# A two-layer graph-attention block with a third attention layer: layer 3's weighted sums as three products of rounded halves

## What was changed

Layer 3's sums per graph were 16 float32 matmuls (four target chunks, four source chunks). They become 48 float32r matmuls: rounded weights by rounded features, rounded weights by the features' remainder, the weights' remainder by rounded features. ScalarE rounds the weights (`hi3`) and, with the scaling that it did before, the features; GpSimd makes the weights' remainder (`lesser3`); VectorE makes the features' remainder (`lesser3`) behind the third elu. The last graph keeps float32 sums. `prob3` and `xl3` lose their second buffer, the elu is written over its exponential, and both norms share one output. All of layer 2's normalisation moves to ScalarE (in steps that have a front). VectorE reads the third head's first sums ahead of the last two weights of the fourth head, and makes layer 3's first masked weights behind the peak of layer 1.

```diff
 # ScalarE
+            def hi3(s, c):
+                act.wait_ge(prob_full[2], s.tail.n * NC + (c + 1))
+                nc.scalar.copy(prob3_hi[:, c, :], prob3[:, c, :]).then_inc(hi3_made, 1)
...
             def scale3(s, c):
                 act.wait_ge(rz3_made, s.tail.n * NC + (c + 1))
-                y3 = xl3[s.tail.slot][:, c, 0:DIM]
-                nc.scalar.activation(y3, y3, ACT.Copy, scale=rz3[:, c:c + 1]).then_inc(y3_made, 1)
+                y3 = xl3[:, c, 0:DIM] if s.last else y3_hi[:, c, :]
+                nc.scalar.activation(y3, xl3[:, c, 0:DIM], ACT.Copy, scale=rz3[:, c:c + 1]).then_inc(y3_made, 1)
...
-                if s.tail and not s.last:
-                    for c in range(NC):
-                        scale3(s, c)
                 if s.t == BATCHES:
+                    halves3(s)
                     leaky_out(s.tail, 0)
                 if s.after and s.t != 0:
                     normalise(s.after, 0, norm1, x_in[s.after.slot], range(NC) if s.front else range(NC // 2, NC))
                 if s.front:
                     elu_exp(0, SUMS.use(s, "head0", 1)[0])
+                if s.front and s.tail:
+                    halves3(s)
...
                 if s.front:
-                    elu_turned(s, 0)
+                    turned_whole(s, "elu0", 0, ACT.Identity, minus_one[:])
+                if s.front and s.back:
+                    normalise(s.back, 1, norm2, xb[s.back.third], range(NC // 2))
+                if s.back:
+                    normalise(s.back, 1, norm2, xb[s.back.third], range(NC // 2, NC))
+                if s.front:
+                    turned_hi(s, "elu0", 0, h2T, 0)
                     elu_exp(1, SUMS.use(s, "head1", 1)[0])
                 if s.back:
-                    normalise(s.back, 1, norm2, xb[s.back.third], range(NC // 2, NC))
 # GpSimd, behind the sum of x and the bias, ahead of layer 1's remainders
+            def lesser3(s, c):
+                pool.wait_ge(hi3_made, s.tail.n * NC + (c + 1))
+                nc.gpsimd.tensor_tensor(prob3_lo[:, c, :], prob3[:, c, :], prob3_hi[:, c, :].bitcast(F32), ALU.subtract
+                                        ).then_inc(lo3_made, 1)
...
 # VectorE
+            def lesser3(s, c):
+                dve.wait_ge(y3_made, s.tail.n * NC + (c + 1))
+                nc.vector.scalar_tensor_tensor(out=y3_lo[:, c, :], in0=xl3[:, c, 0:DIM], scalar=rz3[:, c:c + 1],
+                                               in1=y3_hi[:, c, :].bitcast(F32), op0=ALU.mult, op1=ALU.subtract
+                                               ).then_inc(y3_lo_made, 1)
...
                     nc.vector.engine_nop().then_inc(rows_free, 1)
-                    weights3(s, 0)
                 if s.front:
                     peak(s, "1", 0, xl1[:, :, WIDE:WIDE + HEADS], sc1)
                 if s.t == 0:
                     own_edges(s)
                 if s.tail:
+                    weights3(s, 0)
                     weights3(s, 1)
...
+                if s.t == BATCHES:
+                    for c in range(NC):
+                        lesser3(s, c)
...
-                if s.back:
+                if s.back and not s.front:
 
                     dve.wait_ge(rstd_made[1], s.back.n + 1)
                     for c in range(NC // 2):
...
                 if s.front and s.back:
+                    head_out(2, 0, SUMS.use(s, "head2", 0))
                     head_weights(s, 3, range(2, 4))
                     elu_out(s, s.front, 1)
-                    head_out(2, 0, SUMS.use(s, "head2", 0))
                     head_out(2, 1, SUMS.use(s, "head2", 1))
                     elu_out(s, s.front, 2)
+                    if s.tail:
+                        for c in range(NC):
+                            lesser3(s, c)
                     head_out(3, 0, SUMS.use(s, "head3", 0))
 # TensorE
-            def sum3(b, d):
+            def sum3(b, a, p):
...
+                        weight, y = ((prob3_hi, y3_hi), (prob3_hi, y3_lo), (prob3_lo, y3_hi))[p]
+                        last = nc.tensor.matmul(sums_b[k][:, j * DIM:(j + 1) * DIM], weight[:, c, d * P:(d + 1) * P],
+                                                y[:, c, :], start=(p == 0 and j == 0 and c == 0),
+                                                stop=(p == 2 and j == 1 and c == NC - 1))
...
-                if s.late:
-                    sum3(s.late, 1 if s.t == BATCHES else 0)
+                if s.late and s.t != BATCHES:
+                    sum3(s.late, 0, 0)
                 if s.back:
                     peaks(s, s.back, "2", 1, sc2)
-                if s.late:
-                    if s.t != BATCHES:
-                        sum3(s.late, 1)
-                    sum3(s.late, 2)
+                if s.late and s.t != BATCHES:
+                    sum3(s.late, 1, 0)
+                    sum3(s.late, 0, 1)
+                    sum3(s.late, 1, 1)
+                    sum3(s.late, 0, 2)
...
                 if s.late:
-                    sum3(s.late, 3)
+                    sum3(s.late, 1, 2)
```

More of the change, by code:

```diff
@@ L169, in gat_block, with __init__ @@
         class Norm:
-            def __init__(self, name):
+            def __init__(self, name, out):
                 self.halves = sb(f"halves_{name}", [P, NC, 6])
@@ L176, in __init__ @@
                 self.shift = sb(f"shift_{name}", [P, NC])
-                self.out = sb(f"hn_{name}", [P, NC, DIM])
+                self.out = out
                 self.T = [sb(f"hT_{name}_{i}", [P, KC, NODES], F32R) for i in range(2)]
-        norm1, norm2 = Norm("1"), Norm("2")
+        hn = sb("hn", [P, NC, DIM])
+        norm1, norm2 = Norm("1", hn), Norm("2", hn)
         class Scores:
@@ L197, in gat_block @@
         xl2 = sb("xl2", [P, NC, DIM + 2])
-        xl3 = [sb(f"xl3_{s}", [P, NC, DIM + 2]) for s in range(2)]
+        xl3 = sb("xl3", [P, NC, DIM + 2])
+        y3_hi = sb("y3_hi", [P, NC, DIM], F32R)
+        y3_lo = sb("y3_lo", [P, NC, DIM], F32R)
         prob1 = [sb(f"prob1_{s}", [P, NC, NODES]) for s in range(2)]
         prob2 = sb("prob2", [P, NC, NODES])
-        prob3 = [sb(f"prob3_{s}", [P, NC, NODES]) for s in range(2)]
+        prob3 = sb("prob3", [P, NC, NODES])
+        prob3_hi = sb("prob3_hi", [P, NC, NODES], F32R)
+        prob3_lo = sb("prob3_lo", [P, NC, NODES], F32R)
         rz1 = sb("rz1", [P, 2 * HEADS, 2])
@@ L204, in gat_block @@
         ez = [sb(f"ez_{s}", [P, NC, HEAD_DIM]) for s in range(2)]
-        elu = [sb(f"elu_{s}", [P, NC, HEAD_DIM]) for s in range(2)]
         h2T = [sb(f"h2T_{i}", [P, HEADS, NODES], F32R) for i in range(2)]
@@ L208, in gat_block @@
         rz2 = sb("rz2", [P, NC])
-        low_row = sb("low_row", [P, NODES])
+        low_row = prob2[:, 0, :]
         low_col = sb("low_col", [P, NC])
@@ L217, in gat_block @@
                                                           ].rearrange("p (k f) -> p k f", k=KC)
-        w2_whole, w3_whole = xl2[:], xl3[0][:, 0:KC, :]
+        w2_whole, w3_whole = xl2[:], xl3[:, 0:KC, :]
         att_rows = sb("att_rows", [16, P])
@@ L223, in gat_block @@
         att3 = att[:, 2 * HEADS + 4:16].rearrange("p (t k) -> p k t", t=2)
-        w1_turned, w2_turned, w3_turned = prob3[0][:, 0:2, :], prob3[0][:, 2:4, :], prob3[0][:, 0, :]
+        w1_turned, w2_turned, w3_turned = prob3[:, 0:2, :], prob3[:, 2:4, :], prob3[:, 0, :]
         turn_b = [bank(f"turn{i}") for i in range(2)]
@@ L276, in gat_block @@
         y2_made = sem("y2_made")
-        y3_made = sem("y3_made")
+        y3_made, y3_lo_made = sem("y3_made"), sem("y3_lo_made")
+        hi3_made, lo3_made = sem("hi3_made"), sem("lo3_made")
         ez_made = sem("ez_made")
@@ L408, in step @@
                                             ).then_inc(xb_made, 1)
+                if s.tail and not s.last:
+                    for c in range(NC):
+                        lesser3(s, c)
                 if s.after and s.front:
@@ L434, in from_proj @@
                 use, b = PROJ.use(s, name, i)
+                if name == "proj3" and s.tail:
+                    act.wait_ge(y3_lo_made, s.tail.n * NC + (i + 1))
                 act.wait_ge(proj_full, use + 1)
@@ L503, in exps3 @@
                 act.wait_ge(expo_made, s.tail.n * NC + (c + 1))
-                nc.scalar.activation(prob3[s.tail.slot][:, c, :], prob3[s.tail.slot][:, c, :], ACT.Exp, scale=keep[:, c:c + 1]).then_inc(e3_made, 1)
+                nc.scalar.activation(prob3[:, c, :], prob3[:, c, :], ACT.Exp, scale=keep[:, c:c + 1]).then_inc(e3_made, 1)
             def scale3(s, c):
                 act.wait_ge(rz3_made, s.tail.n * NC + (c + 1))
-                y3 = xl3[s.tail.slot][:, c, 0:DIM]
-                nc.scalar.activation(y3, y3, ACT.Copy, scale=rz3[:, c:c + 1]).then_inc(y3_made, 1)
+                y3 = xl3[:, c, 0:DIM] if s.last else y3_hi[:, c, :]
[3 more added lines that the diff above has]
+                nc.scalar.copy(prob3_hi[:, c, :], prob3[:, c, :]).then_inc(hi3_made, 1)
             def proj1(s, c):
@@ L530, in round_w2_w3, with halves3 @@
```

(68 more changed lines are left out.)

## The computation

```python
h = jnp.maximum(_layernorm(x, axis=-1), 0.0)
x = x + _L0_gnn_ref(adj, h, ...)        # layer 1 (4 heads), elu, layer 2
h = jnp.maximum(_layernorm(x, axis=-1), 0.0)
x = x + _L1_gnn_ref(h, L1_gnn_W, L1_gnn_a, adj)

def _L1_gnn_ref(h, W, a, adj):          # layer 3
    Wh = jnp.matmul(h, W)
    s_i, s_j = Wh @ a[:256, 0], Wh @ a[256:, 0]
    e = _leaky(s_i[:, :, None] + s_j[:, None, :])
    e = jnp.where(adj > 0, e, jnp.float32(-9000000000000000.0))
    attention = jax.nn.softmax(e, axis=1)
    h_prime = jnp.einsum('bij,bjf->bif', attention, Wh)
    return _leaky(h_prime)
```

## Where the time went without the edit

| what | value |
|---|---|
| time, median of 3 runs | 900.27 us (897.73 to 901.47) |
| time of the profiled execution | 903.84 us |
| its span | 902.1 us |
| TensorE matmul busy | 849.7 us (94%) |
| VectorE busy | 671.4 us (74%) |
| ScalarE busy | 503.3 us (56%) |
| GpSimd busy | 361.8 us (40%) |
| mean granted TensorE clock | 0.985 |
| chain that ended last | PE 81%, DVE 14%, issue 3% |

### Its profile

One profiled execution on the slowest core, in us unless ns is written; L12 is line 12 of the kernel. 1 busy time (PEld: TensorE's weight loads), 2 busy tenths in 40 slices (PEclk: granted clock), 3 DMA queues, 4 the chain that ended last, 5 costly groups with the idle time before them and its releaser, 6 DMA issues.

```text
span 902.1 us, 17083 instructions
## 1 busy us (share of the span) xinstructions
PE 849.7 (94%) x6367; PEld 804.4 (89%) x6367; DVE 671.4 (74%) x1797; ACT 503.3 (56%) x1138; POOL 361.8 (40%) x375
## 2 busy tenths in 40 slices
PE   8998979999999999999999999999999999999986
PEld 8887979989999998999999999999999999999875
DVE  5747777877878787787887778788777878878633
ACT  3444755566565555656655565665556566563633
POOL 1632424444344444434444443444344344423330
PEclk9999989999999999999999999999999999999998
DMA  6010100111111011111101111100111110000001
GB/s 216 24 48 25 48 24 3 47 48 47 48 48 35 18 44 47 48 48 48 27 21 48 47 48 48 48 25 24 48 48 48 47 48 25 1 2 24 1 24 47
DMA packets 26832, 36.34 MB, mean 40 GB/s; under 512 B 880, under 2 KB 18176, under 8 KB 26752
## 3 DMA queue, kind: packets, MB, share of 16 engines
q1 hardware_dynamic: 26752, 35.27, 11.9%
HBM read 26.88 MB, written 8.39 MB: 39 GB/s over the span
## 4 chain that ended last, share of the span: by engine, by line
PE 81%; DVE 14%; issue 3%; ACT 1%; DMA 1%; POOL 0%; SPq 0%; DVEq 0%; ACTq 0%
PE sums L1105 39%; PE proj L1071 17%; PE sums L1144 11%; DVE prob L879 4%; PE rows L1088 4%; PE turn L1057 3%; PE turn L1122 3%; DVE halves L715 2%; DVE rel L766 2%; PE rows L1080 1%; DVE prob L824 1%; DVE prob L779 1%; PE sums L1159 1%; DVE top L741 1%; DVE stats L727 1%
## 5 line engine op out<-in xcount | busy, mean ns | idle before, releaser
L1105 PE MATMUL sums<-y,prob 128*128 128x129 f32 x2048 | 248.9, 279 | 19.5 <-issue 19.0
L1105 PEld LDWEIGHTS sums<-y,prob 128*128 128x128 f32 x2048 | 241.2, 195 | 24.6 <-issue 22.8
L779 DVE SCALAR_TENSOR_TENSOR prob<-rows,r,mask 128x512 f32<-128x512 f32 x320 | 221.2, 742 | 28.4 <-PE rows L1088 28.4
L1071 PE MATMUL proj<-w,hT 128*128 128x264 f32 (+2 forms) x1152 | 157.5, 292 | 1.7 <-POOL hT L375 1.1
L375 POOL TENSOR_TENSOR hT<-whole,hT 128x512 fp32r<-128x512 f32 x62 | 78.0, 1280 | 179.9 <-ACT hT L451 179.9
L1071 PEld LDWEIGHTS proj<-w,hT 128*128 128x128 f32 x1152 | 146.6, 192 | 3.5 <-POOL hT L375 1.3
L436 ACT COPY xl<-proj 128x258 f32<-128x258 f32 (+2 forms) x256 | 95.7, 374 | 82.1 <-PE proj L1071 78.9
L375 POOL TENSOR_TENSOR h2T<-whole,h2T 128x512 fp32r<-128x512 f32 x64 | 82.4, 1287 | 98.8 <-ACT h2T L451 98.8
L1105 PE MATMUL sums<-xl,prob 128*128 128x257 f32 x512 | 114.0, 379 | 0.0
L1144 PE MATMUL sums<-xl,prob 128*128 128x256 f32 x480 | 110.3, 378 | 0.0
L1105 PEld LDWEIGHTS sums<-xl,prob 128*128 128x128 f32 x512 | 95.6, 189 | 13.7 <-DVE prob L779 0.3
(11 more groups left out here) (106 smaller groups left out, 1114.6 us busy)
## 6 DMA issues: line engine op xcount, KB each, us to landing
adj_in<-in_adj SPq DMA_DIRECT2D x16, 1024.0 KB, 5.0
x_in<-in_x SPq DMA_DIRECT2D x16, 512.0 KB, 3.8
out_x<-o SPq DMA_DIRECT2D x15, 512.0 KB, 3.0
prob<-in_L_gnn_W SPq DMA_DIRECT2D x1, 512.0 KB, 4.6
xl<-in_L_gnn_W SPq DMA_DIRECT2D x1, 512.0 KB, 7.3
out_x<-prob SPq DMA_DIRECT2D x2, 256.0 KB, 2.2
xl<-in_L_gnn_W SPq DMA_DIRECT2D x1, 256.0 KB, 7.5
bias<-in_L_gnn_b SPq DMA_DIRECT2D x1, 256.0 KB, 7.4
```

The source lines that it names most:

```text
L779: nc.vector.scalar_tensor_tensor(out=into[:, c, :], in0=rows_b[k][:], scalar=sc.r[:, c, i:i + 1], in1=mask[b.slot][:, c, :], op0=ALU.max, ...
L1071: last = nc.tensor.matmul(proj_b[b][:, 0:n], parts[a][:, k, c * P:(c + 1) * P], w[v][k], start=(k == 0 and a == 0 and v == 0), stop=(k == ...
L1105: last = nc.tensor.matmul(sums_b[k][:, j * n:(j + 1) * n], weight[:, c, d * P:(d + 1) * P], y(c), start=(c == 0), stop=(c == NC - 1))
```

## Expected

TensorE was taken to bound a full step of about 52.8 us; -1.1 - 0.5 + 0.5 = -1.1 us per step, 14 us over 13 full steps, with about 2 us given back in the drain, made 888 us, range 875 to 900.

## Measured

Change in run time: +1.0%.

The change made the kernel slower: 911.02 us against 901.47 us (medians of five runs each; the 900.27 us of the table is the median of the first three), a ratio of 1.010 with a 95% interval of 1.006 to 1.014. The prediction was 888 us, with 875 to 900 as its range.

A forecast was written before the change was run, and what follows sets the result against it.

The forecast's parts named there:

- the cheaper sums of layer 3: Layer 3's sums on TensorE: 48 products of rounded halves take 5.8 us instead of 6.92 us, 1.1 us less per graph.
- the hole ahead of the first layer's peaks: TensorE's 0.5 us wait there goes away when layer 3's first masked weights move behind the peak.
- a later turn of the fourth elu: VectorE's four remainders ahead of that elu move its turn 0.2 us sooner to 1.0 us later, likeliest 0.5 us later.
- the two old holes close: On TensorE, 1.21 us ahead of the fourth head's sums and 0.5 us ahead of the first layer's peaks go away.
- VectorE decides when the fourth elu comes: At the fourth elu's turn: four remainders take VectorE 1.4 to 2.6 us, filling idle time of 0.80 and 0.18 us.
- the prediction's top price of 2.6 us: Upper price of VectorE's four remainders, from an elu that took 1.32 us beside GpSimd and 0.69 us alone.
- the price of the hole: TensorE at the fourth elu's turn: the freed 1.21 us are lost there; no fall of the clock was priced.
- the drain: After the full steps, remainders ahead of the second norm's moments give back about 2 us.
- The rival named in the prediction: VectorE runs remainders and fourth elu slowly beside GpSimd; about 0.6 us net more waits per step, 908 us; slower 0.13.

## Afterwards

### Why the prediction was wrong

**The cause of the measured outcome.** VectorE's four features' remainders, ahead of its reading of the fourth head's sums, open a hole of 2.25 us on TensorE in every step, and behind that hole TensorE's clock falls to half in about every second step. With the remainders taken away and everything else of the change kept, the kernel took 863.5 us instead of 911.0 us. With the hole filled by useless matmuls it took 898.3 us, so 12.7 of those 47.5 us were the clock. The other 34.8 us are the remainders' delay itself: 28.7 us in the last twelve full steps (2.39 us each), 3.0 us ahead of them and 3.1 us in the drain. With the same four remainders moved behind the fourth head's second sums the kernel took 879.5 us.

The forecast was 888 us, 23 us under the measured 911. Its sum for a step was -1.1 us for the cheaper sums of layer 3, -0.5 us for the hole ahead of the first layer's peaks and +0.5 us for a later turn of the fourth elu, together -1.1 us. The terms can be read off three stretches of TensorE's step (us, one step of each kind; the first has layer 3's sums and the first layer's peaks in it, the second ends at the turn of the fourth elu):

| stretch | before | after, clock kept | after, clock fallen | predicted change |
|---|---|---|---|---|
| turn of the mask to turn of layer 2's nodes | 36.14 | 34.50 | 34.50 | -1.6 |
| from there to the turn of the fourth elu | 9.83 | 11.04 | 11.04 | +0.5 |
| from there to the next turn of the mask | 6.82 | 6.81 | 8.33 | 0 |

The first row came as forecast (-1.64), the second was too small by 0.7 us, and the third, the clock, was left out.

**Right: layer 3's sums get cheaper.** It was put at 1.1 us per graph, from 6.92 us in float32 (four times 1.73 us). The 48 products measured 5.73 us (0.95 + 3.83 + 0.95), so 1.19 us less.

**Right: the two old holes close.** The 0.55 us ahead of the first layer's peaks and the 1.21 us ahead of the fourth head's sums are gone. Together with the cheaper sums they are worth 2.8 us per step: the step without the remainders took 49.97 us, the old one 52.78 us. That is what the change would have given if the remainders had cost TensorE nothing.

**Right in kind, too small in size: VectorE decides when the fourth elu comes.** The prediction saw that the freed 1.21 us would be lost at VectorE, and let the turn of the fourth elu come 0.5 us later, with a range of 0.2 us sooner to 1.0 us later, from a price of 1.4 to 2.6 us for the remainders. They took 2.7 us. The turn moved from 9.83 us behind the turn of layer 2's nodes (421.25 less 411.42) to 11.04 us (420.25 less 409.21): 1.2 us, above the top of that range. With the clock kept, this one term explains the step: -1.64 + 1.21 = -0.43 us, which is 52.35 against 52.78 us. Over 13 steps its 0.7 us are 9 of the 23 us.

The price isn't even over the four: beside GpSimd's remainder of 1.27 us the first took 1.57 us, the others 0.47 us each:

```profile
L859 DVE SCALAR_TENSOR_TENSOR y_lo<-xl,rz,y_hi x4: 472/472/1570, 414.1 to 416.4; 128x256 fp32r<-128x256 f32 x4
```

(duration in ns: least, median, most). With the remainders moved clear of GpSimd all four took 476 to 480 ns. This reads as a wait until GpSimd is nearly through, not as a slower rate: the first remainder loses 1.10 us where GpSimd's instruction has 1.29 us to go (414.15 to 415.44), the third elu 0.64 us (1.33 less 0.69) of 0.78 us (412.90 to 413.68), and the mask, in the kernel with ScalarE's copies put first, 0.30 us of 0.44 us. The loss is each time what is left of GpSimd's instruction, less 0.14 to 0.19 us. So the prediction's top price of 2.6 us, which took the slow elu for a rate that holds for all four remainders, came near the measured 2.7 us by luck. The Trainium skill, page "SBUF — State Buffer", section "Who interferes with whom", says that a VectorE instruction with two SBUF inputs contends with a GpSimd instruction that reads SBUF, that the lock on the ports they share is exclusive, and that issue order decides who blocks. The trace agrees that one blocks: 1.57 us is 0.47 us plus 1.10 us, most of the 1.27 us. On the order it says nothing in this case, since the remainder is recorded 0.02 us ahead of GpSimd's instruction (414.15 against 414.17).

**The step that failed: the price of the hole.** The prediction foresaw idle time on TensorE (the freed 1.21 us "are lost there", and the turn 0.5 us later) and charged it at its length. What TensorE does after standing still for about 2 us in one piece was put at nothing, without a reason. The full steps of the kernel before gave no sign of it: their longest hole is 1.21 us, and their clock is whole. But the first steps of the same trace did. Behind a hole of 2.23 us the turn of an elu took 1.11 us instead of 0.60 us, at half clock (the rows below the first: stretch, length, TensorE's busy time and count, granted clock, DMA share, GB/s):

```profile
51.81 1.11 PE L1122 MATMUL turn<-ident,elu 128*128 128x128 f32 x4 [2.23 <-DVE elu L806]
...
44.89:49.57 4.68, 4.68 (x40) 1.00 0.00 0
49.57:51.80 2.23, 0.00 (x1) 0.97 0.00 0
51.80:55.10 3.30, 3.29 (x16) 0.50 0.64 243
```

After the change, seven of the last twelve full steps ran at half clock behind the hole, with the turn at 0.96 instead of 0.60 us and twelve projection matmuls at 2.95 instead of 1.69 us; each such step was 1.5 us longer. Seven times 1.5 us turn a small gain per step into a loss, and the clock as a whole is 12.7 of the 23 us of the miss. The Trainium skill, page "TensorE: Matmul & The Clock Gate", section "Part 1: The HAM clock gate (the "warmup" mystery)", says that activity is what releases the throttle. The trace agrees: with useless matmuls in the hole and nothing else changed, the granted clock stayed at 1.00 through all of the last twelve full steps.

**Also short: the drain.** It was charged 2 us and cost 3.6 us (108.1 against 104.5 us from the last turn of the mask to the end). Its last matmul group differs from execution to execution (8.0 to 9.25 us, behind the same hole of 1.90 us). Without that group the drain took 95.3 us before and 99.1 us after; it took 96.8 us with the hole filled, 94.8 us with the remainders of the steps moved, and 92.4 us without any remainders. So 2.4 us are the clock's, about 2.0 us come with the last step's hole, and about 2.4 us with the remainders that stay in the other place or in the drain, while the rest of the change saves 2.9 us there. These are differences of single executions.

**The rival named in the prediction** (VectorE at its slow price beside GpSimd, 908 us) came nearest to the time, but not for its reason: only the first of the remainders was slow, the fourth elu ran at its fast 0.69 us, and without the clock's fall the kernel would have stood at 898.3 us, inside the range but still 10 us above the forecast.

**Not the cause:** ScalarE's list, in which the copy that TensorE waits for stands behind the fourth elu's exponential. With the copies put first the hole moved to the turn of the fourth elu, grew to 2.56 us, and the kernel took 920.7 us.

### What to carry to other kernels

When work is added to an engine that "has idle time", follow what stands behind it in that engine's list to the next instruction that the bounding engine waits for: 1.7 to 2.8 us of VectorE work cost 47.5 us in one place and 15.9 us (879.4 less 863.5) a few instructions later. Where a change leaves TensorE one longer hole in place of small ones, price it twice, as idle time and as a possible fall of the clock behind it. Look for a hole of that length anywhere in the trace that you have, first steps and drain included, and read the granted clock behind it; and look at the clock step by step, since a mean of 0.97 hides a half clock. Filling the hole with matmuls on a free bank tells the two apart in one run.

### What was not expected of the hardware

- Whether the clock fell behind the same hole varied from step to step within one execution: behind 2.25 us in seven of twelve steps, behind 2.56 us in nine of twelve; behind the 1.21 us of the kernel before and the 0.65 us left with the remainders moved, in none. The runs don't show where the bound lies.
- Useless matmuls made the kernel faster: 20 turns of the identity per step, 898.3 us instead of 911.0 us. The kernel before already has 34 of them in its drain (`keep_busy`), and the change makes them 40, which the diff above leaves out; its full steps have none.
- The conversion of the mask (128x2048, int32 to bf16) also depends on GpSimd: 1.22 us apart from it, 1.52 us where it overlapped a GpSimd remainder that had begun 0.83 us earlier. The wait goes the other way too: with VectorE's remainders moved, a GpSimd remainder that began 0.78 us behind the mask's conversion took 2.17 us instead of 1.28 us, at no visible cost to TensorE.
